# Stacks spread over the expert stages, gates stored behind the loads, row maxima and mask checks in other places

## What was changed

- In experts 0 the stack of each batch's keys is issued in thirds, one for a stage: batch 0 at stages 9, 10, 11 (it was whole, at stage 10), batch 1 at 13, 14, 15 (it was whole, behind the last stage).
- In both layers the second half's gates are stored at stage 8, behind the loads of its weights, instead of stage 7.
- The first row maximum of each chunk stands right behind the scores, ahead of the projections and the weighing.
- The two transfers that put the ones beside the far queries are issued by SyncE, not by ScalarE.
- ScalarE runs one exp of a column ahead of its wait for the first shift, so that the table for exp is loaded there; in layer 0 it copies the transposed tokens ahead of the keys' second and third parts.
- In layer 0 VectorE normalizes the tokens first, then compares mask piece 0, then splits the mask rows; pieces 1 to 3 are compared behind the near queries (pieces 0 and 1 were compared ahead of them).

```diff
         keep = sb("keep", [64, 1])
+        warm = sb("warm", [P, 1])
...
                     steps = max_steps(b, c)
                     scores(pe, b, c, masked)
+                    for step in steps[:1]:
+                        max_scores(pe, *step, masked)
                     project_ahead(pe, b, c)
-                    for step in steps[:-1]:
-                        max_scores(pe, *step, masked)
                     if c > 0:
                         weigh(pe, b, c - 1)
                     elif b > 0:
                         weigh(pe, b - 1, CH - 1)
-                    for step in steps[-1:]:
+                    for step in steps[1:]:
                         max_scores(pe, *step, masked)
...
                     stack_far_q(sp)
+                    sp.wait_ge(s["ones_kept"], 1)
+                    stack_q_ones(sp, slice(QA, NTOK), s["q_ones_far"])
...
                         act.wait_ge(w_in, W_IN)
-                        for th in range(TH):
-                            act_k(act, 0, th, (aux, bank[0], bank[1])[th])
+                        act_k(act, 0, 0, aux)
...
                     transpose_copy(act, q)
+                    if L == 0:
+                        for th in range(1, TH):
+                            act_k(act, 0, th, bank[th - 1])
...
                         fill(2)
+                    nc.scalar.activation(warm[:, :], ones_f[:, 0:1], ACT.Exp)
                     act.wait_ge(s["shift_turned"], 1)
...
-                    stack_q_ones(act, slice(QA, NTOK), s["q_ones_far"])
...
+                    norm_apply(dve, q, x_sb, xn)
...
+                    if L == 0:
+                        compare(0)
                         dve.wait_ge(mr_in, 32)
                         nc.vector.tensor_scalar(m_row[:, :], m_row[:, :], -MASK_LIMIT, MASK_LIMIT, ALU.max, ALU.min)\
                             .then_inc(mr_split, 1)
...
                         nc.vector.tensor_tensor(mr_part[2], m_left[:, :], mr_part[1], ALU.subtract)\
                             .then_inc(mr_split, 1)
-                    norm_apply(dve, q, x_sb, xn)
...
                         check_large(differ, mask_first, 0)
                         dve.wait_ge(s["large_checked"], 3)
-                        for r in range(2):
-                            compare(r)
                     dve_queries(dve, q_near, slice(0, QA), 1, 1)
                     if L == 0:
-                        for r in range(2, PIECES):
+                        for r in range(1, PIECES):
                             compare(r)
...
-            def stack_next(sp, b):
-
-                for th in range(TH):
-                    cols = slice(TK * th, TK * th + TK)
-                    for part in range(3):
...
+            def stack_next(sp, b, th):
+
+                cols = slice(TK * th, TK * th + TK)
+                for part in range(3):
+                    sp.wait_ge(s[("k_hi_ready", "k_mid_ready", "k_lo_ready")[part]], TH * b + th + 1)
+                    for t in range(TERMS):
+                        if K_PART[t] == part:
+                            sp.dma_start(k_stack[t:P:GROUP, b, :, cols], k_part[part][:, cols])\
+                                .then_inc(s[f"stacked{th}"], 16)
...
                     for m in range(2, STAGES):
                         load(sp, m)
-                        if m == E - 1:
+                        if m == E:
                             hd["store_gates"](sp, 1)
                         load_gates(sp, m)
-                        if L == 0 and m == 10:
-                            stack_next(sp, 0)
+                        if L == 0 and 9 <= m < 9 + TH:
+                            stack_next(sp, 0, m - 9)
+                        if L == 0 and 13 <= m < 13 + TH:
+                            stack_next(sp, 1, m - 13)
                         if L == 1 and m == 12:
                             store_out(sp, 0)
                     if L == 0:
-                        stack_next(sp, 1)
                         sp.wait_ge(s["shift_cleared"], 32)
```

More of the change, by code:

```diff
@@ L1243, in _ @@
                             .then_inc(s["q_scaled"], 1)
[L1244 to L1256, removed]
                     norm_apply(dve, q, x_sb, xn)
@@ L1291, in _ @@
                     if L == 0:
+                        compare(0)
+                        dve.wait_ge(mr_in, 32)
+                        nc.vector.tensor_scalar(m_row[:, :], m_row[:, :], -MASK_LIMIT, MASK_LIMIT, ALU.max, ALU.min)\
+                            .then_inc(mr_split, 1)
+                        dve.wait_ge(mr_split, 1)
+                        nc.vector.tensor_copy(mr_part[0], m_row[:, :]).then_inc(mr_split, 1)
+                        dve.wait_ge(mr_split, 2)
+                        nc.vector.tensor_tensor(m_left[:, :], m_row[:, :], mr_part[0], ALU.subtract)\
+                            .then_inc(mr_split, 1)
+                        dve.wait_ge(mr_split, 3)
+                        nc.vector.tensor_copy(mr_part[1], m_left[:, :]).then_inc(mr_split, 1)
+                        dve.wait_ge(mr_split, 4)
+                        nc.vector.tensor_tensor(mr_part[2], m_left[:, :], mr_part[1], ALU.subtract)\
+                            .then_inc(mr_split, 1)
                         dve.wait_ge(s["first_rows_in"], 16)
```

## The computation

```python
x = x + tanh(g_xattn[0]) * L0_xattn(layernorm(x), ctx, ctx, mask_ff0, ...)   # softmax(-QK/sqrt(8) + mask) V
x = x + tanh(g_ffn[0])   * L0_ffn(layernorm(x), ...)                         # top 1 of 8: gelu(x W1 + b1) W2 + b2
x = x + tanh(g_xattn[1]) * L1_xattn(layernorm(x), ctx, ..., mask_fk0)        # softmax((QK + mask)/sqrt(128)) V, Wout
x = x + tanh(g_ffn[1])   * L1_ffn(layernorm(x), ...)                         # layernorm, top 2 of 8, residual
```

## Where the time went without the edit

| what | value |
|---|---|
| median of 3 runs | 1094.15 us (1092.88 to 1097.45) |
| the profiled execution: its time, its span | 1096.67 us, 1095.1 us |
| TensorE matmul busy | 966.5 us, 88% |
| VectorE, ScalarE, GpSimd busy | 643.1, 602.2, 379.5 us |
| granted TensorE clock, mean of the span | 0.925 |
| 110 to 400 us (attention 0): TensorE busy | 285.66 of 290 us |
| 438 to 500 us, 500 to 570 us (experts 0): TensorE busy | 59.81 of 62, 55.94 of 70 us |
| 570 to 620 us (start of layer 1): TensorE busy, clock | 26.65 of 50 us, 0.62 |
| 1010 to 1035 us (experts 1, about stage 7): TensorE busy, clock | 18.58 of 25 us, 0.92 |

### Profiler output for the unedited kernel

One profiled execution on the slowest core, in us unless ns is written; L12 is line 12 of the kernel. 1 busy time (PEld: TensorE's weight loads), 2 busy tenths in 40 slices (PEclk: granted clock), 3 DMA queues, 4 the chain that ended last, 5 costly groups with the idle time before them and its releaser, 6 DMA issues. The chain is left out here.

```text
span 1095.1 us, 36154 instructions
## 1 busy us (share of the span) xinstructions
PE 966.5 (88%) x15724; PEld 611.0 (56%) x15724; DVE 643.1 (59%) x917; ACT 602.2 (55%) x868; POOL 379.5 (35%) x517
## 2 busy tenths in 40 slices
PE   4269999999999987999764799999999998869798
PEld 3135666666666665454431466666666666635344
DVE  5755666666666664454236466666666666435433
ACT  5254666666666655353321466666666666624342
POOL 5545544554455400021211255545544551101000
PEclk7566999999999998899885899999999999979899
DMA  9885766667666524435453355664565452103232
GB/s 220 191 235 143 194 158 185 179 170 200 174 177 187 154 79 107 130 111 132 120 130 113 85 138 147 153 156 118 151 150 145 128 131 72 42 29 111 84 120 82
DMA packets 126132, 151.39 MB, mean 138 GB/s; under 512 B 23216, under 2 KB 112121, under 8 KB 125522
## 3 DMA queue, kind: packets, MB, share of 16 engines
q1 hardware_dynamic: 124002, 148.26, 50.6%
q10 hardware_dynamic: 1344, 0.58, 0.3%
q0 software_dynamic: 624, 0.17, 0.2%
HBM read 71.35 MB, written 0.67 MB: 66 GB/s over the span
## 5 line engine op out<-in xcount | busy, mean ns | idle before, releaser
L908 DVE TENSOR_REDUCE mx<-ring 120x2 f32<-120x1000 f32 x372 | 446.3, 1200 | 241.9 <-PE ring L638 241.9
L887 ACT ACTIVATE e_sb<-wide 128x896 f32<-128x896 f32 (+1 forms) x384 | 352.0, 918 | 239.1 <-PE wide L672 208.4
L695 PE MATMUL bank<-e_sb,v_sb 128*32 128x168 f32 (+1 forms) x3072 | 193.1, 323 | 5.0 <-issue 2.3
L638 PE MATMUL ring<-shared,q_all 64*56 64x500 bf16 x1488 | 154.7, 405 | 29.5 <-DVE mx L908 19.1
L1686 DVE TENSOR_TENSOR u_all<-ffb,e_sb 128x448 f32<-128x448 f32 x128 | 80.4, 662 | 140.3 <-DMA e_sb<-gate_scratch 94.4
L672 PEld LDWEIGHTS wide<-q_all,shared 64*128 64x128 bf16 x6144 | 110.1, 96 | 86.4 <-issue 82.1
L672 PE MATMUL wide<-q_all,shared 64*128 64x56 bf16 x6144 | 152.9, 187 | 2.8 <-issue 1.8
L596 PE MATMUL bank<-ctx_sb,w_k 128*128 128x250 f32 x352 | 126.9, 446 | 8.3 <-DMA ctx_sb<-in_ctx_t 6.3
L1142 POOL TENSOR_TENSOR k_f<-k_f,k_hi 128x500 f32<-128x500 f32 x90 | 105.3, 1170 | 62.5 <-ACT k_f L845 56.3
L607 PE MATMUL bank<-w_v,ctx_sb 128*128 128x128 f32 (+1 forms) x696 | 126.1, 306 | 0.0
L1466 PE MATMUL wide<-u_all,w_sb 128*128 128x448 f32 x256 | 118.9, 552 | 4.1 <-DVE u_all L1686 4.1
(11 more groups left out here) (206 smaller groups left out, 778.4 us busy)
## 6 DMA issues: line engine op xcount, KB each, us to landing
shared<-k_hi SPq DMA_DIRECT2D x288, 125.0 KB, 3.1
shared<-k_mid SPq DMA_DIRECT2D x192, 125.0 KB, 2.9
ctx_sb<-in_ctx_t SPq DMA_DIRECT2D x31, 750.0 KB, 5.6
shared<-k_lo SPq DMA_DIRECT2D x96, 125.0 KB, 3.2
mask_sb<-in_mask SPq DMA_DIRECT2D x102, 109.4 KB
ffb<-in_fw SPq DMA_DIRECT2D x32, 256.0 KB, 3.5
w_sb<-in_fw SPq DMA_DIRECT2D x32, 256.0 KB, 2.7
e_sb<-gate_scratch SPq DMA_DIRECT2D x32, 224.0 KB, 3.6
```

What stands on the lines that cost most here:

```text
L638: m = nc.tensor.matmul(dst[64 * pp:64 * pp + S, h, 0:TK], q_all[side, 2 * i + pp, q0:q0 + S], k_stack[side, b % NK, 2 * i + pp, cols], sta ...
L695: nc.tensor.matmul(acc[32 * j:32 * j + 32, 0:3 * S], v_sb[0:keys(c), b % 2, c, j, 0:32], e_sb[0:keys(c), c % 3, 4 * S * j:4 * S * j + 3 * ...
L887: nc.scalar.activation(e_sb[0:keys(c), c % 3, :].rearrange("k (p h q) -> k p h q", h=2, q=S), wide[c % 2][0:keys(c), :, 0:4 * TR].rearrang ...
L908: nc.vector.tensor_reduce(out=mx[0:64 + S, b % 2, n // 4, n % 4, :], in_=ring_at(k)[0:64 + S, :, 0:TK], axis=AX, op=ALU.max).then_inc(s["r ...
```

## A guess before measuring

The prediction took TensorE to bound both attention stages, so the change could win only where it stands idle. Its terms summed as 1094 - 1 - 6.5 - 5.5 + 2.5 = 1083.5 us, range 1074 to 1092.

## Timing with the edit

The kernel now needs 1.6% less time.

The changed kernel takes 1077.29 us (median of 4 runs, 1074.48 to 1079.46); the kernel before takes 1093.97 us (4 runs). The ratio is 0.9841, with a 95% interval of 0.9807 to 0.9874: minus 17.4 us, between minus 21.1 and minus 13.8. The execution profiled after took 1078.45 us, with a span of 1076.6 us; before, 1095.1 us.

What follows compares the result with a forecast made beforehand.

Steps and rivals of the forecast that it cites:

- Gates of layer 1: Layer 1's experts: with the second gates stored behind stage 8's loads, these are issued some 6 us sooner; minus 6.5 us.
- a new wait for the gates: Layer 1's experts: the new gates need store plus load while four units of 1.5 us run; 1 us left for it.
- the pair of matmuls behind the wait: Layer 1's experts: TensorE's next two matmuls after its 5.89 us idle take 1.86 us, about double.
- Experts 0: Layer 0's experts: stacks in thirds regain 13 us, 7 us return in short waits, gate store costs 0.5; net minus 5.5 us.
- The long wait: Layer 0's experts: the nine-part block of stacks holds back stage 11 by 11.7 us, and TensorE idles 7.95 us.
- the slow matmuls after it: Layer 0's experts: slow matmuls after the 7.95 us idle cost 2 us more.
- the tail of 3.4 us: End of layer 0's experts: the second block delays the next layer's first work to 571.16; 3.4 us to regain.
- short waits for weights: Layer 0's experts: thirds stand ahead of the next stage's load five times, so 7 us return in short waits.
- The gate store: Layer 0's experts: the gate store costs 0.5 us.
- The start: Layer 0's start: the mask split ends near 25 us, and part of the delay reaches the first row maxima; plus 2.5 us.
- The row maxima, the early exp table and the shorter ScalarE queue: Attention, mostly the first row of each layer: row-maximum matmuls ahead of the projections change neighbours, not work; together minus 1 us.
- The strongest way to slower: Scratch rows land the full 7 us late, TensorE warms up later, short waits reach 13 us: 1097 us; slower 0.07.

## Review

### Why the prediction was right in direction and low in size

The forecast was 1083.5 us, with 1074 to 1092 as its range; the kernel takes 1077.29 us. **The main cause of the gain is the order of SyncE's program in the two expert stages.** With the gates' store moved alone the kernel is 8.0 us faster (4.8 to 11.2), with the stacks spread alone 6.7 us (3.4 to 9.9); together 14.7 of the 17.4 us of the whole change, whose interval (13.8 to 21.1) holds this sum. That the rest, 2.7 us, has a cause of its own isn't shown.

- **Gates of layer 1, forecast minus 6.5 us: right mechanism, too small.** The idea was that SyncE waits for the second gates ahead of the loads of stage 8, and that TensorE stands 5.89 us for these weights. It holds: with the store still ahead of these loads, but behind stage 7's own gates, TensorE still waited 3.82 us for the weights, and the time showed no difference (ratio 1.0001, 0.9973 to 1.003); with it behind the loads of stage 8 the wait went, and the end of experts 1 got 8.2 us shorter. Two terms were mis-sized. The forecast kept 1 us for a new wait for the gates, but TensorE was busy 13.86 of the next 14 us. And it named only the pair of matmuls behind the wait as slow: that pair is worth 0.9 us, three pairs were slow, and they cost 2.4 us. (The terms as the forecast names them, 5.89 + 0.9 - 1, add up to 5.8 us and not to its 6.5.) With both put right, 5.89 + 2.4 is 8.3 us; 8.2 to 8.75 us were measured.
- **Experts 0, forecast minus 5.5 us: right mechanism, too small.** The long wait (7.95 us) behind the block of nine parts, the slow matmuls after it and the tail of 3.4 us ahead of the barrier were read rightly, and experts 0 went from 132.6 to 123.5 us. The term that missed is what should come back in short waits for weights behind the thirds of a stack. It was put at 7 us and measured 4.1, in four waits (4.9 with the stacks alone). A load is used 8.3 to 8.6 us after its stage begins, as forecast, but one of the five thirds brought no wait at all, and the others 0.5 to 1.5 us. The gate store, put at 0.5 us, cost nothing in this trace: TensorE was busy 28.00 of 28 us around it. What was measured adds up: 7.95 us of wait, 1.2 us of slow matmuls (put at 2), 3.5 us of tail and 0.5 us of an early wait, less 4.1, make 9.1 us.
- **The start, forecast plus 2.5 us: not borne out.** The idea was that the mask rows are split some 7 us later and that a part of this reaches the first row maxima and stays in the time. The split ended 9.1 us later, at 27.25 instead of 18.14 us, and the rows were read back 2.3 us later, as their writes took 11.2 to 13.2 us to land and not 18.7 to 20.0. In the changed kernel's trace the first row maxima began 2.05 us later, close to the forecast, but with the new start alone 0.36 us later; kernels with the old start began them anywhere from 47.14 to 51.86 us, so that one trace can't size this. The step that failed is that the delay stays to the end: alone the new start measured between minus 4.4 and plus 0.9 us, and that leaves out 2.5.
- **The row maxima, the early exp table and the shorter ScalarE queue, forecast minus 1 us: not refuted.** The row maxima alone gave a ratio of 1.0014 (0.998 to 1.0049); the first row of attention 1 was 0.67 us shorter than before in every profile with that order. The exp table and the queue weren't tried alone. With them the first exp of layer 1 starts 4.93 us behind the copy of the first shift, where it took 8.09, but all of attention 1 is only 0.3 us shorter than with the row maxima alone (390.34 against 390.65 us).
- **The strongest way to slower** (1097 us) needed 13 us of short waits and mask rows 7 us late; 4.1 and 2.3 us came.

Summed with what was measured, the two expert terms give 14.7 us, where the forecast had 12.0; taking the 2.5 us at the start out as well, the sum is 1078.3 us, against 1077.29 measured.

### What to carry to other kernels

A queue's program is a chain of its own: where it waits for a late result, look at what stands behind that wait, and put everything that can go without the result ahead of it. A block of transfers in such a queue is cheap in pieces that fit into the slack of a stage, and dear as a whole: 11.6 us of issuing in one block cost 8 us at once, while the same in thirds cost nothing to 2.4 us a stage in the three traces that have them. When an idle stretch of TensorE goes, count the slow matmuls of the whole stretch behind it, not only the first pair. And a small term at a kernel's start can't be read from one trace, where the same program moves by more.

### What the runs showed of the hardware that was not expected

The clock early in attention 0 isn't a matter of the program alone. Four kernels have the same instructions up to experts 0: the kernel before, the one with the second gates' store behind the loads of stage 8, the one with it behind stage 7's gates, and the one with the stacks in thirds. Their granted clock from 76 to 92 us was 0.58, 0.53, 0.51 and 0.89. The busy times by window of the third, then of the fourth (columns: window, length, busy time of TensorE, its weight loads, VectorE, ScalarE and GpSimd with their numbers of instructions, granted clock, DMA share, GB/s):

```profile
76.00:92.00 16.00, 14.60 (x168) 7.02 (x168) 9.40 (x9) 6.16 (x8) 5.73 (x6) 0.51 0.63 155
92.00:108.00 16.00, 15.71 (x289) 9.52 (x290) 9.51 (x11) 9.71 (x14) 10.25 (x15) 0.85 0.57 153
108.00:124.00 16.00, 16.00 (x355) 10.95 (x353) 10.95 (x12) 10.45 (x15) 5.51 (x11) 1.00 0.85 212
```

```profile
76.00:92.00 16.00, 11.69 (x194) 6.12 (x195) 10.56 (x10) 6.59 (x9) 5.74 (x6) 0.89 0.58 142
92.00:108.00 16.00, 13.45 (x274) 8.54 (x277) 9.11 (x10) 9.66 (x14) 13.06 (x19) 0.97 0.60 160
108.00:124.00 16.00, 16.00 (x311) 10.82 (x312) 8.83 (x10) 8.94 (x13) 0.99 (x2) 0.82 0.76 205
```

The fourth does more matmuls up to 92 us, but it then waits 2.1 us, up to 106.51 us, for the transfer that brings the shift of a later row, and its clock from 108 to 124 us is 0.82 where the third has 1.00. Both reach experts 0 within 0.3 us of each other (436.27 and 436.60 us). The changed kernel goes the fourth's way too; what its TensorE waited for longest between 110 and 435 us (us in total, times, longest):

```profile
PE wide L673 <- DMA q_all<-shift_sb: 4.0, 4, 2.4
```

The kernel before has 0.8 us of this wait there. So in these traces what TensorE gains in the first rows comes back as waits for the transfers that feed it; which queue or engine paces them wasn't tried. Over all four, experts 0 begin between 434.02 and 438.55 us, a spread of 4.5 us in one program.
